# A gated cross-attention and expert block: layer norm of the next batch's rows taken one head slot later

## The chip, the cores and the metric

The kernel runs on one core of one Trainium2 chip. The metric is device time in microseconds (us) of one execution. Engines are named as in the profile: PE is TensorE's matmul, PEld its weight load, DVE is VectorE, ACT is ScalarE, POOL is GpSimd and SP is SyncE, which issues most of the DMAs here.

## What is computed

```python
def _layernorm(x, axis=-1, eps=1e-05):
    m = jnp.mean(x, axis=axis, keepdims=True)
    v = jnp.var(x, axis=axis, keepdims=True)
    return (x - m) / jnp.sqrt(v + eps)

# x: (4, 512, 512), ctx_2048: (4, 1024, 512), 16 heads of 128
x = x + tanh(g_xattn[0]) * xattn(_layernorm(x), ctx_2048, Wq, Wk, Wv, Wo)
x = x + tanh(g_ffn[0]) * moe(_layernorm(x), router_gate, expert_gate_up, expert_down)
```

The cross-attention is the usual one: q from the normalized rows of x, k and v from the context, softmax over 1024 keys, then Wo. The change touches only the first layer norm, and of it only where its instructions stand. The second line (eight experts, two of them per token) is a stage of its own, behind the attention, and is not touched.

## The kernel before, in words

**Slots.** The attention works through 4 batches of 16 heads, 64 heads in all. Each head has a slot n, and r = n % 16 is the head within its batch. In a slot the engines work on several heads at once: scores and exponentials of head n, products with V of head n - 1, the output projection of head n - 2, and the projections k, q and v for head n + 1. STEPS (lines 177 to 181) gives one order of steps for a slot, and every engine goes through this same list and issues, in that order, its own part of each step. An engine's queue is strictly in order, so a wait of one step holds back everything of later steps on that engine.

**The steps that matter here**, in the order of the list: "s" 0 and 1 (scores of a 128-row tile on PE; DVE then takes the row maxima, line 569), "e" 0 and 1 (ACT's exponential), "o" 0 (output projection; DVE adds it into acc, line 604), "k" 0 (first half of the next head's keys: PE projects, ACT writes kT_first_hi, DVE writes kT_first_lo, line 544), "s" 2 and 3 with "o" 1 and 2, "p" 0 to 3 (the turned probabilities: ACT writes pT_hi from the buffer called moved, DVE writes pT_lo of the even ones and POOL that of the odd ones), "t" 0 (DVE turns a block of probabilities), "k" 1 (kT_second_hi and kT_second_lo), "o" 3, "v" 0 and "v" 1 (two tiles of the values), then the products with V, "q" 0 and "v" 2 and 3. Each value is split into a high and a low part, and each product is three matmuls (products, lines 17 to 23).

**What PE waits for.** The projections k, q and v share two PSUM banks in turn. A projection may start when DVE has written the low part of the one two before it (wait_for_bank, line 650): "v" 0 waits for kT_first_lo, and "v" 1 for kT_second_lo. "s" 2 waits for exponential 0, "s" 3 for exponential 1.

**Heads at the start.** Slot 0 has neither "p", "pv" nor "o", and slot 1 has no "o", as there is no head that far back.

**Preparation of the next batch.** While batch b - 1 runs, batch b (1, 2 and 3) is made ready. PREPARATION (line 202) names, by r, steps that are put ahead of a step of the list. Before the change: in slot r = 1 the statistics (ln_stats: BATCH_NORM_STATS2 of four row tiles, line 611, two ahead of "k" 0 and two ahead of "q" 0, and ln_aggr, line 616, ahead of "v" 2), in r = 2 the square root (ln_std, on ACT, line 517), its reciprocal (line 620) and the first two normalized row tiles (ln_rows, line 625), in r = 3 the other two. All of it but ln_std is DVE's.

**SP's queue.** In each slot SP issues the weight loads of the next head, the load of Wo's rows (waits for a step in the middle of the slot), the 16 DMAs of moved (they wait for the last "p" of the slot, so they go out near its end and land in the next slot), and then load_pieces (line 337): in r = 0 the load of the next batch's x into stage[:, 2] (line 348, 1024 KB), in r = 0 to 7 four pieces of the context, and in r = 3 the store of the normalized rows to the DRAM buffer xn_rows (line 359, 1024 KB) behind a wait for xn_ready. In r = 8 to 11 the rows come back from xn_rows in another order (line 365), behind a wait for that store. In slots 17, 33 and 49 (r = 1) SP also stores acc and loads the next batch's x into it, with a wait between the two, ahead of the DMAs of moved (lines 374 to 382).

The DVE side of the first moved step, and the store:

```python
elif kind == "ln_stats":
    dve.wait_ge(x_loaded, 16 * (b + 1))
    for t in i:
        nc.vector.bn_stats(ln_stats[:, t], xn[:, t]).then_inc(ln_stats_ready, 1)

if r == 3:
    sp.wait_ge(xn_ready, QT * (b + 1))
    if b > 1:
        sp.wait_ge(pieces_loaded[2], 16 * PIECES * KT * (b - 1))
    sp.dma_start(xn_v, xn).then_inc(xn_stored, 16)
```

Of the kernel before, what the change touches and what calls it, by code (L numbers as in the profile page):

```python
# [25 lines left out]
def attention(nc, x, ctx_in, g_xattn, wq, wk, wv, wo, x2):  # L26
# [42 lines left out]
    with ExitStack() as stack:  # L69
        def sb(name, shape, dt=F32):  # L70
            return stack.enter_context(nc.sbuf_tensor(name, shape, dt))

        def halves(name, shape):
            return sb(name + "_hi", shape, F32R), sb(name + "_lo", shape, F32R)
# [4 lines left out]
        def sem(name):  # L79
# [10 lines left out]
        ln_stats = sb("ln_stats", [P, QT, 6])  # L90
        ln_mv = sb("ln_mv", [P, QT, 2])
        ln_std = sb("ln_std", [P, QT])
        ln_rstd = sb("ln_rstd", [P, QT])
# [11 lines left out]
        v = halves("v", [P, 2, ST, PAIR])  # L105
# [94 lines left out]
        LOW_ON_POOL = (0, 1, 8, 9, 4, 5, 10, 11)  # L200

        PREPARATION = {
            1: [(("k", 0), [("ln_stats", (0, 1))]), (("q", 0), [("ln_stats", (2, 3))]), (("v", 2), [("ln_aggr", 0)])],
            2: [(("q", 0), [("ln_std", 0)]), (("v", 2), [("ln_rstd", 0), ("ln_rows", (0, 1))])],
            3: [(("k", 0), [("ln_rows", (2, 3))])],
            **{9 + part: [(("k", 0), [("flip", part)])] for part in range(5)},
            14: [(("k", 0), [("flip", 5)]), (("t", 0), [("high", 0), ("high", 1), ("high", 2), ("low", 0), ("low", 1)]),
                 (("q", 0), [("high", 3), ("low", 2)]), (("v", 2), [("high", 8), ("low", 3), ("low", 8)]),
# [43 lines left out]
        def next_batch(n):  # L252

            return n // H + 1 if 0 <= n < (B - 1) * H else None
# [50 lines left out]
        def _(sp):  # L305
# [31 lines left out]
            def load_pieces(n):  # L337

                b, r = next_batch(n), n % H
                if r in (0, 4):  # L340

                    if b == 1:
                        sp.wait_ge(fill_done, FILLS)
                    else:
                        sp.wait_ge(conv_low_dve, len(LOW_ON_DVE) * (b - 1))
                        sp.wait_ge(conv_low_pool, len(LOW_ON_POOL) * (b - 1))
                if r == 0:
                    sp.dma_start(xn, x_v[b]).then_inc(x_loaded, 16)
                if r < 2 * PIECES:
                    half, c = r // PIECES, r % PIECES  # L350
                    with nc.allow_non_contiguous_dma(reason="blocks of 32 columns"):
                        for k in range(KT):
                            sp.dma_start(stage[32 * c:32 * (c + 1), half, k].rearrange("p (a i) -> p a i", i=32),
                                         ctx_pieces[b, half, c, k]).then_inc(pieces_loaded[half], 16)
                if r == 3:
                    sp.wait_ge(xn_ready, QT * (b + 1))
                    if b > 1:
                        sp.wait_ge(pieces_loaded[2], 16 * PIECES * KT * (b - 1))
                    sp.dma_start(xn_v, xn).then_inc(xn_stored, 16)
                if 2 * PIECES <= r < 3 * PIECES:  # L360
                    c = r % PIECES
                    sp.wait_ge(xn_stored, 16 * b)
                    with nc.allow_non_contiguous_dma(reason="blocks of 32 columns"):
                        for k in range(KT):
                            sp.dma_start(stage[32 * c:32 * (c + 1), 2, k].rearrange("p (a i) -> p a i", i=32),
                                         xn_pieces[c, k]).then_inc(pieces_loaded[2], 16)

            def slot(n, ring):

                if filling(n):  # L370
                    first_loads()
                load_weights(n + 1)
                load_wo(n)
                if n >= H and n % H == LOOKBACK - 1:
                    stored = n // H - 1

                    sp.wait_ge(out_bank_free, 1 + QT * H * (stored + 1))
                    sp.dma_start(x2_v[stored], acc[:]).then_inc(acc_moved, 16)
                    if stored < B - 1:

                        sp.wait_ge(acc_moved, 16 * (2 * stored + 2))
                        sp.dma_start(acc[:], x_v[stored + 1]).then_inc(acc_moved, 16)
                if has(n, 0, N - 1):
                    if n == 0:
                        sp.wait_ge(blocks_done, QT)
                    else:


                        sp.wait_ge(pT_low[1], ST // 2 * n)
                    for a in range(NB):  # L390
                        for c in range(NB):
                            sp.dma_start(moved[BLK * c:BLK * (c + 1), a],
                                         blocks[BLK * a:BLK * (a + 1), c]).then_inc(blocks_moved, 16)
                if next_batch(n) is not None:
                    load_pieces(n)
# [1053 lines left out]
def flamingo_block(nc, x, ctx_2048, g_xattn, g_ffn, wq, wk, wv, wo, router, gate_up, down, out):  # L1449
    B, S, D = x.shape  # L1450
    sums = nc.dram_tensor("sums", [B * S + 2 * P, D], F32, kind="Internal").ap()
    x2 = sums[0:B * S].rearrange("(b s) d -> b s d", b=B)
    attention(nc, x, ctx_2048, g_xattn, wq, wk, wv, wo, x2)
    experts(nc, x2, sums, g_ffn, router, gate_up, down, out)
# [24 lines left out]
```

## Time and profile before

| | us |
|---|---|
| median of 3 runs | 2203.88 |
| the three runs | 2203.88, 2203.98, 2199.91 |
| the profiled execution, its own time | 2200.57 |
| its span, first to last instruction | 2198.7 |
| of the span: first slot 0 at | 35.65 |

Positions in the trace are us from the span's start. In this text a slot begins where DVE begins its first row maximum (line 569) of that head, and lasts until the next slot begins. In a row of the timeline the two first numbers are start and duration, and the brackets hold the idle time of the engine just before the instruction, with what ended it. "x2" means two instructions merged in one row. A row of the windows view has the stretch, its length, and then the busy time (and number of instructions) of PE, PEld, DVE, ACT and POOL, the granted TensorE clock as a share of full speed, the mean busy share of the DMA engines and GB/s.

### The profile page before, as it was taken

Reading aid. Unit: us, or ns where it says so; the run is one execution under the profiler, and the core shown is the slowest. Engines: PE = TensorE matmul, PEld = TensorE weight load, DVE = VectorE, ACT = ScalarE, POOL = GpSimd, SP = SyncE. Lnnn points to the kernel's source line nnn. Section 1 sums busy time; section 2 is a strip of 40 time slices with the busy share of each in tenths; the row PEclk is TensorE's granted clock in tenths of the full one; section 3 lists DMA queues with packets and bytes.
Section 4 is the critical chain, followed back from the end, with each engine's and each line's share of the span. In section 5 each row is a group of like instructions: output and inputs, shape, how many; then the busy total and the mean of one; then the engine's idle time right before and its main releaser. Section 6 shows DMA issues by size and latency. Waiting matters only on the chain. (4 is left out here: it accounts for less than half of the span.)

```text
span 2198.7 us, 29442 instructions
## 1 busy us (share of the span) xinstructions
PE 2071.1 (94%) x10526; PEld 1753.1 (80%) x10526; DVE 1461.1 (66%) x2118; ACT 1097.2 (50%) x1993; POOL 812.5 (37%) x562
## 2 busy tenths in 40 slices
PE   8899999998999999999999999999999996749995
PEld 6788888887888888878888888888888884737774
DVE  5676677776766777867667777677666665773331
ACT  4455555554555555645555556555555553423332
POOL 1333333453333333523333334333333332154553
PEclk9999999999999999999999999999999998559998
DMA  4565555445565555456655554454444442734666
GB/s 138 135 144 125 124 121 124 116 115 145 126 143 122 122 120 120 105 131 163 144 125 125 125 120 116 110 147 112 112 114 113 113 94 91 239 106 90 107 107 142
DMA packets 248720, 274.33 MB, mean 125 GB/s; under 512 B 100728, under 2 KB 182648, under 8 KB 248512
## 3 DMA queue, kind: packets, MB, share of 16 engines
q1 hardware_dynamic: 238544, 247.64, 45.8%
q0 software_dynamic: 9888, 24.81, 5.9%
q8 instruction: 86, 1.41, 0.3%
q14 instruction: 58, 0.48, 0.1%
q10 hardware_dynamic: 144, 0.00, 0.0%
HBM read 118.40 MB, written 26.02 MB: 66 GB/s over the span
## 5 line engine op out<-in xcount | busy, mean ns | idle before, releaser
L410 POOL TENSOR_TENSOR pT_lo<-moved,pT_hi 128x512 fp32r<-128x512 f32 x252 | 326.5, 1307 | 651.5 <-ACT pT_hi L445 612.1
L481 ACT ACTIVATE probs<-ps_scores,neg_max 128x1024 f32<-128x1024 f32 x252 | 281.4, 1117 | 143.3 <-DVE neg_max L569 115.1
L569 DVE TENSOR_REDUCE neg_max<-ps_scores 128x1 f32<-128x1024 f32 x256 | 313.3, 1224 | 35.2 <-PE ps_scores L23 24.3
L576 DVE STREAM_TRANSPOSE blocks<-probs 128x1024 f32<-128x1024 f32 x252 | 311.4, 1236 | 0.0
L21 PE MATMUL ps_proj<-wvp_hi,ctxT_hi 128*128 128x256 f32 x1024 | 291.6, 285 | 13.4 <-DVE kT_second_lo L544 8.4
L445 ACT ACTIVATE pT_hi<-moved 128x512 fp32r<-128x512 f32 x504 | 276.9, 625 | 40.3 <-DMA moved<-blocks 35.7
L22 PE MATMUL ps_proj<-wvp_lo,ctxT_hi 128*128 128x256 f32 x1024 | 290.8, 284 | 0.0
L23 PE MATMUL ps_proj<-wvp_hi,ctxT_lo 128*128 128x256 f32 x1024 | 290.7, 284 | 0.0
L544 DVE TENSOR_TENSOR v_lo<-ps_proj,v_hi 128x256 fp32r<-128x256 f32 x256 | 106.1, 415 | 175.7 <-ACT v_hi L445 174.8
L21 PEld LDWEIGHTS ps_proj<-wvp_hi,ctxT_hi 128*128 128x128 f32 x1024 | 196.7, 192 | 24.7 <-DVE kT_second_lo L544 8.2
L21 PE MATMUL ps_proj<-ctxT_hi,wqk_hi 128*128 128x512 f32 x512 | 202.5, 396 | 1.9 <-DVE ctxT_lo L544 1.9
L21 PE MATMUL ps_oT<-pT_hi,v_hi 128*128 128x512 f32 x512 | 201.6, 394 | 2.7 <-DVE pT_lo L544 2.5
L22 PEld LDWEIGHTS ps_proj<-wvp_lo,ctxT_hi 128*128 128x128 f32 x1024 | 196.9, 192 | 7.3
L23 PE MATMUL ps_proj<-ctxT_hi,wqk_lo 128*128 128x512 f32 x512 | 201.6, 394 | 0.0
L22 PE MATMUL ps_proj<-ctxT_lo,wqk_hi 128*128 128x512 f32 x512 | 201.2, 393 | 0.0
L22 PE MATMUL ps_oT<-pT_lo,v_hi 128*128 128x512 f32 x512 | 201.0, 393 | 0.0
L23 PE MATMUL ps_oT<-pT_hi,v_lo 128*128 128x512 f32 x512 | 199.4, 390 | 0.0
L410 POOL TENSOR_TENSOR woh_lo<-wo_raw,woh_hi 128x512 fp32r<-128x512 f32 x64 | 83.4, 1304 | 312.8 <-ACT woh_hi L445 312.8
L410 POOL TENSOR_TENSOR wqk_lo<-wqk_raw,wqk_hi 128x1024 fp32r<-128x1024 f32 (+1 forms) x64 | 153.5, 2399 | 121.2 <-ACT wqk_hi L445 121.2
L23 PEld LDWEIGHTS ps_proj<-wvp_hi,ctxT_lo 128*128 128x128 f32 x1024 | 196.8, 192 | 0.0
L445 ACT ACTIVATE v_hi<-ps_proj 128x256 fp32r<-128x256 f32 x256 | 97.7, 381 | 181.7 <-PE ps_proj L23 181.7
L544 DVE TENSOR_TENSOR pT_lo<-moved,pT_hi 128x512 fp32r<-128x512 f32 x252 | 182.0, 742 | 8.4 <-ACT pT_hi L445 5.8
(220 smaller groups left out, 4403.0 us busy)
## 6 DMA issues: line engine op xcount, KB each, us to landing
moved<-blocks SPq DMA_DIRECT2D x1008, 128.0 KB, 2.4
wqk_raw<-in_L_xattn_Wk_dram SPq DMA_DIRECT2D x64, 256.0 KB, 3.4
wqk_raw<-in_L_xattn_Wq_dram SPq DMA_DIRECT2D x64, 256.0 KB, 3.2
wv_raw<-in_L_xattn_Wv_dram SPq DMA_DIRECT2D x32, 512.0 KB, 5.1
wo_raw<-in_L_xattn_Wo_dram SPq DMA_DIRECT2D x64, 256.0 KB, 2.6
w_raw<-_ffn_expert_gate_up_dram SPq DMA_DIRECT2D x32, 256.0 KB, 3.8
stage<-in_ctx_dram SPq DMA_DIRECT2D x96, 64.0 KB, 2.5
stage<-in_x_dram SPq DMA_DIRECT2D x4, 1024.0 KB, 6.2
```

Source lines behind the costliest of these rows:

```text
L21: pe.matmul(out, s_high, m_high, start=first, stop=False)
L22: pe.matmul(out, s_high, m_low, start=False, stop=False)
L23: return pe.matmul(out, s_low, m_high, start=False, stop=last)
L410: nc.gpsimd.tensor_tensor(out, whole, high.bitcast(F32), ALU.subtract).then_inc(ready, 1)
L445: nc.scalar.activation(out, in_, ACT.Copy, scale=scale).then_inc(ready, 1)
L481: nc.scalar.activation(probs[:, i % 2] if n < N - 1 else last_probs[:, i], ps_scores[i % 2][:], ACT.Exp, bias=neg_max[:, ring, i:i + 1], a ...
L544: nc.vector.tensor_tensor(out, whole, high.bitcast(F32), ALU.subtract).then_inc(ready, 1)
L569: nc.vector.tensor_reduce(neg_max[:, ring, i:i + 1], ps_scores[i % 2][:], AX_X, ALU.max, negate=True).then_inc(max_ready, 1)
L576: nc.vector.transpose(blocks[:, :, i].rearrange("p c k j -> p k c j"), probs[:, i % 2].rearrange("p (k c j) -> p k c j", c=NB, j=BLK)).the ...
```

## The change

The three entries of PREPARATION for slots r = 1, 2 and 3 stand in r = 2, 3 and 4, ahead of the same steps as before, and SP's store of the normalized rows stands in r = 4. The load of x stays in r = 0.

```diff
         PREPARATION = {
-            1: [(("k", 0), [("ln_stats", (0, 1))]), (("q", 0), [("ln_stats", (2, 3))]), (("v", 2), [("ln_aggr", 0)])],
-            2: [(("q", 0), [("ln_std", 0)]), (("v", 2), [("ln_rstd", 0), ("ln_rows", (0, 1))])],
-            3: [(("k", 0), [("ln_rows", (2, 3))])],
+            2: [(("k", 0), [("ln_stats", (0, 1))]), (("q", 0), [("ln_stats", (2, 3))]), (("v", 2), [("ln_aggr", 0)])],
+            3: [(("q", 0), [("ln_std", 0)]), (("v", 2), [("ln_rstd", 0), ("ln_rows", (0, 1))])],
+            4: [(("k", 0), [("ln_rows", (2, 3))])],
             **{9 + part: [(("k", 0), [("flip", part)])] for part in range(5)},
...
-                if r == 3:
+                if r == 4:
                     sp.wait_ge(xn_ready, QT * (b + 1))
```

## Rows read from the trace of the kernel before

**Rows 1.** The page, busy time of each engine over the whole span.
```profile
PE 2071.1 (94%) x10526; PEld 1753.1 (80%) x10526; DVE 1461.1 (66%) x2118; ACT 1097.2 (50%) x1993; POOL 812.5 (37%) x562
```

**Rows 2.** The windows view, one row for each of slots 1, 2, 17, 18, 33, 34, 50.
```profile
55.66:90.52 34.86, 28.29 (x133) 24.16 (x132) 19.11 (x30) 14.36 (x26) 11.14 (x7) 0.85 0.60 139
90.52:118.35 27.83, 27.83 (x145) 23.69 (x144) 22.30 (x29) 16.73 (x30) 9.04 (x6) 1.00 0.55 130
...
510.09:545.88 35.79, 30.29 (x145) 25.46 (x144) 21.86 (x35) 14.12 (x26) 11.21 (x7) 0.90 0.61 158
545.88:575.07 29.19, 28.06 (x145) 23.75 (x144) 24.15 (x29) 16.84 (x30) 9.51 (x6) 1.00 0.68 149
...
966.87:1002.88 36.01, 30.64 (x145) 25.72 (x144) 21.85 (x35) 14.19 (x26) 11.17 (x7) 0.91 0.59 156
1002.88:1031.21 28.33, 28.07 (x145) 23.74 (x144) 23.29 (x30) 16.85 (x30) 9.97 (x6) 1.00 0.66 144
...
1450.90:1480.15 29.25, 28.10 (x145) 23.75 (x144) 20.02 (x26) 15.11 (x27) 9.26 (x6) 1.00 0.66 157
```

**Rows 3.** Line 611 (ln_stats): what its engine waited for, us and times.
```profile
  DMA stage<-in_x_dram: 22.5, 3
```

**Rows 4.** Timeline of slot 1 (55.66 to 90.52), ACT, PE and DVE.
```profile
63.52 2.19 ACT L445 ACTIVATE pT_hi<-moved 128x512 fp32r<-128x512 f32 x4 [3.19 <-DMA moved<-blocks]
...
64.75 0.39 PE L23 MATMUL ps_proj<-ctxT_hi,wqk_lo 128*128 128x512 f32 x1
...
67.53 1.28 DVE L611 BATCH_NORM_STATS2 ln_stats<-stage 128x6 f32<-128x512 f32 x2 [9.28 <-DMA stage<-in_x_dram]
...
69.45 0.58 PE L21 MATMUL ps_proj<-wvp_hi,ctxT_hi 128*128 128x256 f32 x1 [4.31 <-DVE kT_first_lo L544]
```

**Rows 5.** Timeline of slot 17, DVE and PE.
```profile
519.99 1.29 DVE L611 BATCH_NORM_STATS2 ln_stats<-stage 128x6 f32<-128x512 f32 x2 [6.66 <-DMA stage<-in_x_dram]
...
523.72 0.80 PE L21 MATMUL ps_out<-woh_hi,oT_hi 128*128 128x512 f32 x1 [5.50 <-DVE acc L604]
```

**Rows 6.** Timeline of slot 50 (from 1450.90), by engine; last, DVE in slot 18.
```profile
1461.08 2.20 ACT L445 ACTIVATE pT_hi<-moved 128x512 fp32r<-128x512 f32 x4 [4.82 <-DMA moved<-blocks]
...
1462.31 2.98 POOL L410 TENSOR_TENSOR pT_lo<-moved,pT_hi 128x512 fp32r<-128x512 f32 x2 [14.39 <-ACT pT_hi L445]
...
1462.79 1.37 DVE L544 TENSOR_TENSOR pT_lo<-moved,pT_hi 128x512 fp32r<-128x512 f32 x1 [0.35 <-ACT pT_hi L445]
...
1465.24 0.65 DVE L544 TENSOR_TENSOR kT_second_lo<-ps_proj,kT_second_hi 128x512 fp32r<-128x512 f32 x1
...
1463.20 0.28 PE L21 MATMUL ps_proj<-wvp_hi,ctxT_hi 128*128 128x256 f32 x1
...
1465.94 0.39 PE L21 MATMUL ps_proj<-wvp_hi,ctxT_hi 128*128 128x256 f32 x1 [1.15 <-DVE kT_second_lo L544]
...
555.84 3.25 DVE L544 TENSOR_TENSOR pT_lo<-moved,pT_hi 128x512 fp32r<-128x512 f32 x2
```

**Rows 7.** The start of the program: a pause of PE, and the window around it.
```profile
11.97 0.50 PE L21 MATMUL ps_proj<-ctxT_hi,wqk_hi 128*128 128x512 f32 x1 [1.93 <-DVE ctxT_lo L544]
...
10.00:16.90 6.90, 4.66 (x15) 3.27 (x15) 5.98 (x15) 4.74 (x7) 3.66 (x2) 0.75 1.07 371
```

**Rows 8.** Timeline of slot 2, DVE, then ACT.
```profile
95.91 0.69 DVE L544 TENSOR_TENSOR kT_first_lo<-ps_proj,kT_first_hi 128x512 fp32r<-128x512 f32 x1 [2.15 <-ACT kT_first_hi L445]
...
111.98 0.69 DVE L561 SCALAR_TENSOR_TENSOR qT_lo<-ps_proj,qT_hi 128x512 fp32r<-128x512 f32 x1 [1.64 <-ACT qT_hi L445]
...
112.79 3.08 DVE L625 TENSOR_SCALAR stage<-stage,ln_mv,ln_rstd 128x512 f32<-128x512 f32 x2
...
109.47 1.28 ACT L517 ACT_TABLE_LOAD   x1
...
111.35 0.60 ACT L445 ACTIVATE qT_hi<-ps_proj 128x512 fp32r<-128x512 f32 x1 [0.29 <-PE ps_proj L23]
```

**Rows 9.** The page, section 6: the store of the normalized rows, KB and us to landing.
```profile
xn_rows<-stage SPq DMA_DIRECT2D x3, 1024.0 KB, 5.5
```

## The prediction

> **What bounds the kernel now.** I read the page first, for which engine could be the bound: PE is busy 94% of the span and no other engine over 80% [rows 1]. A mean over unlike stages does not say what one slot waits for, so I cut the trace into slots with the windows view, and this is the view to look at longest [rows 2]. Slot 2 is the usual case: 27.83 us long and PE busy for all of it. Slots 1, 17 and 33, the three with r = 1 in which statistics are taken, are 34.86, 35.79 and 36.01 us long, and PE is busy in only 28.29, 30.29 and 30.64 of that. Their granted clock is lower too, 0.85 to 0.91 of full speed, where the usual slot has 1.00.
>
> Then I asked for what line 611 waited: DVE stood idle 22.5 us in three places until the load of x landed [rows 3]. Last, the timeline ties this to PE. In slot 1 DVE was idle for 9.28 us when the load released it at 67.53; behind the statistics in its queue stands kT_first_lo, and PE waited 4.31 us for that [rows 4]. In slot 17 the same wait of 6.66 us on DVE becomes a pause of 5.50 us on PE, through the row maxima and acc updates queued behind [rows 5]. So in these three slots the bound is not PE but a 1 MB load that was issued at the end of the slot before, and the wait is on the path that sets the end, since every later slot is PE from end to end.
>
> **What the change removes.** Slots 17 and 33 hold the full set of a regular slot's steps, so without the wait they should take slot 2's 27.83 us: 35.79 - 27.83 = 7.96 and 36.01 - 27.83 = 8.18 us saved [rows 2]. That includes the lower clock: the pause in slot 17 was 5.50, the rest is TensorE at its 1.2 GHz level after it.
>
> Slot 1 needs its own sum, as it has no "o" steps. PE began its last matmul of "k" 1 at 64.75 [rows 4]; in slots without a pause 512-column matmuls follow at about 0.23 us (slot 2's 27.83 us divided by its 120 such matmuls, two of 256 columns counted as one), so "v" 0 could begin at 64.98, which is 9.32 after the slot's start. In slot 50 "v" 0 begins at 1463.20, 12.30 after its start [rows 6]. Slot 1 can therefore be 2.98 shorter than 27.83: 24.85 us, if nothing else is late. But something is. Its turned probabilities arrive late: ACT starts pT_hi at 63.52 after waiting for moved [rows 4], 7.86 into the slot, and that transfer is issued in slot 0, so the change leaves it alone. Slot 50 shows what follows such an arrival: from ACT's start at 1461.08 to the end of kT_second_lo at 1465.24 + 0.65 = 1465.89 are 4.81 us [rows 6]. Slot 50 paid 29.25 - 27.83 = 1.42 for an end 14.99 into the slot, so 13.57 is free, and in slot 1, 2.98 earlier, 10.59 is. There kT_second_lo would end at 63.52 + 4.81 = 68.33, 12.67 into the slot: **a new pause, this time before "v" 1, that costs 2.1 us**. What was late behind x is late behind moved.
>
> Does that pause lower the clock? Nearest rows: slot 50's pause reads 1.15 in its row and the slot kept 1.00 [rows 2, 6]; a pause of 1.93 at the start of the program stands in a window with clock 0.75 [rows 7]. Slot 50 lost 1.42 where its row reads 1.15, so mine would read about 1.8, nearer to 1.93, and I take a fall. Its price from that window: 6.90 x (1 - 0.75) / 0.5 = 3.45 us at the 1.2 GHz level, of which half, 1.7, is lost. Slot 1: 24.85 + 2.1 + 1.7 = 28.7, saved **6.2** (between 10.0 with no pause and 5.3 with DVE's pair as in slot 18, next part).
>
> **What POOL can add in slot 1.** DVE and POOL write their pT_lo at the same time there. In slot 50 DVE's second one took 1.37, with POOL's two running from 1462.31 to 1465.29, while an undisturbed one of this size takes 0.69 as kT_first_lo does; in slot 18 a pair took 3.25, where slot 50's took 0.69 + 0.35 + 1.37 = 2.4 [rows 6, 8]. I take slot 50's; slot 18's is the upper bound, 0.8 more. The Trainium skill, page "SBUF — State Buffer", section "Who interferes with whom", says that a VectorE instruction with two SBUF inputs and a GpSimd instruction that reads SBUF exclude each other for a whole instruction, the first to start going first. The 1.37 agrees. By that rule alone the order at 64 us is open, and the sum lies anywhere up to those 0.8 us.
>
> **What it adds and moves.** Per batch these instructions go to the next slot, three times over.
> - Statistics ahead of "k" 0, 2 x 0.64 = 1.28 [rows 4]: DVE is idle 2.15 there in slot 2, waiting for ACT's kT_first_hi [rows 8]. Cost nothing. The x load has landed by then: at 67.53, and slot 2 starts after 82. Without that cover it would be 1.28 per batch, 3.8 in all.
> - Statistics ahead of "q" 0, another 1.28: idle 1.64 there [rows 8]; and ln_aggr, on 128x6 elements, comes behind it ahead of "v" 2. Nothing; 1.28 without cover.
> - ln_std with its table load, 1.28 and a root of 128x4 elements on ACT, now in slot 3: in slot 2 it left ACT 0.29 idle before qT_hi [rows 8]. Slot 3 has the same list of steps around "q" 0, so it fits again. Uncovered: about 1.5 per batch.
> - The row tiles, 3.08 for the first two [rows 8] beside POOL's split of the weights, now in slot 3 with the same POOL step at the same place. Slot 2 stayed at 27.83 with them. The other two, ahead of "k" 0 in slot 4, fit into the same 2.15.
> - In SP's queue the store passes one slot's issues: the load of Wo's rows, 16 DMAs of moved, four context pieces and the weight loads. It lands 5.5 us after issue [rows 9] and is wanted in r = 8, three slots on. Its wait for the rows ends before SP gets there, since SP comes behind moved at the slot's end and the rows are done ahead of "k" 0. Nothing is queued behind it that is due at once.
> - POOL's queue holds none of the moved steps.
>
> **Slots 18 and 34** already lose 1.36 and 0.50 [rows 2], as slot 50 (1.42) does without any preparation: SP's swap of acc in the slot before makes moved late. A DVE that is late there would be hit by an added 1.28. But the statistics stand ahead of "k" 0, before moved is needed, in the 2.15 of idle time, so I leave both as they are: 0 change, between -1.9 (both free) and +1.0 (both as slot 50).
>
> **The sum.** 6.2 + 7.96 + 8.18 = 22.3 us. The profiled execution took 2200.57, of which the span is 2198.7: 2200.6 - 22.3 = 2178.3. It lies 3.3 below the median of the three runs (2203.88), and by the median it is 2181.6. I put the forecast between them, **2180.0**. No change means within 0.2% of 2203.88, 4.4 us, about what a measurement of this kernel can tell.
>
> **The rivals.**
> - *Slot 1 loses less* (0.22): the pause is there but the clock stays up, gain 24.0, or DVE wins the order against POOL and the pause shrinks, gain up to 26.1: 2174.5 to 2179. For: the fall at 11.97 came when PE had hardly begun, slot 50's did not fall. Against: 1.8 is nearer to 1.93.
> - *POOL first* (0.08): DVE waits out both of POOL's pT_lo in slot 1, 0.8 less gained, 2181. For: slot 18's 3.25. The Trainium skill's "SBUF — State Buffer", same section, makes this order as good as the other.
> - *The swap takes over* (0.12): in slots 17 and 33, now 8 us shorter, SP's swap of acc and the DMAs of moved run later against the slot, and slots 18 and 34 get slot 50's loss plus a fall of the clock each, up to 1.0 + 2 x 1.7 = 4.4: 2184 to 2186. For: slot 50. Against: its clock stayed at 1.00.
> - *The wait only moves* (0.03): x is still not there in slot 2, gain under 4.4, 2200 to 2204. Against: 15 us of room.
> - *The new places cover nothing* (0.03), the one that ends slower: were the moved work exposed on DVE and ACT in slots 2 to 4, per batch 2 x 1.28 + 2 x 3.08 on DVE (the last two tiles at most like the first two) and 2 x 1.28 on ACT (the table for the exponential comes back again), 11.3, three times 33.8 against 22.3: 2200.6 + 11.5 = 2212.1. It decides from about two thirds exposed on. Against: slots 2 and 18 carry most of this work now, and slot 2 is 27.83.
>
> **How the numbers follow.** The forecast has 0.52. Range: from 2178.3 less 4.7 (no pause in slot 1, slots 18 and 34 a little better) to 2181.6 plus 6.4 (POOL first and the swap), 2173.5 to 2188.0; it leaves out the last two rivals and the tails. Faster: all but those two, 0.94; same 0.03; slower 0.03.
>
> **What would show it.** Line 611 should have no idle time behind x. Slots 17 and 33 should be 27.8 with PE busy throughout at clock 1.00, slot 1 some 27 to 29 with its one pause ended by kT_second_lo and not kT_first_lo, slots 2 to 4, 19, 20, 35 and 36 at 27.83. It is wrong if any of slots 2 to 4 grows by over 1 us, if slots 17 or 33 keep more than 2 us over 27.83, or if slot 1 shows no pause.

## The result, and the profile after

The changed kernel took 2178.12 us (median of 4, 2177.65 to 2182.03) against 2202.08 for the kernel before (median of 4); the ratio is 0.9895, interval 0.9878 to 0.9913. The forecast was 2180.0.

The windows view of the changed kernel, slot by slot: slots 1, 2, 3, 4, 17, 18, 33, 34, 50, and last everything from slot 62 on. The columns are those of [rows 2].

```profile
56.42:84.88 28.46, 26.66 (x133) 22.84 (x132) 17.94 (x23) 14.49 (x26) 11.61 (x7) 0.94 0.73 171
84.88:112.70 27.82, 27.82 (x145) 23.69 (x144) 21.94 (x34) 15.10 (x27) 8.83 (x6) 1.00 0.53 129
112.70:140.53 27.83, 27.83 (x145) 23.69 (x144) 22.30 (x29) 16.84 (x29) 11.45 (x7) 1.00 0.50 114
140.53:168.36 27.83, 27.83 (x145) 23.69 (x144) 20.18 (x28) 15.51 (x28) 8.83 (x6) 1.00 0.55 133
504.65:532.49 27.84, 27.84 (x145) 23.69 (x144) 19.28 (x27) 14.22 (x26) 11.24 (x7) 1.00 0.77 201
532.49:561.92 29.43, 28.07 (x145) 23.74 (x144) 24.04 (x34) 15.21 (x27) 9.30 (x6) 1.00 0.70 149
953.63:981.46 27.83, 27.83 (x145) 23.69 (x144) 19.27 (x26) 14.27 (x26) 11.22 (x7) 1.00 0.74 202
981.46:1010.91 29.45, 28.09 (x145) 23.75 (x144) 24.04 (x35) 15.22 (x27) 9.28 (x6) 1.00 0.64 143
1430.68:1459.02 28.34, 28.09 (x145) 23.75 (x144) 19.95 (x26) 15.21 (x27) 9.32 (x6) 1.00 0.64 153
1765.18:2180.12 414.94, 318.71 (x1508) 262.99 (x1506) 197.08 (x417) 145.22 (x287) 153.19 (x131) 0.82 0.51 123
```

Against [rows 2]: slots 17 and 33 have become regular, with PE busy from end to end at clock 1.00, 7.95 and 8.18 us shorter. Slot 1 is 6.40 shorter. Slots 2, 3 and 4, which took over the work, stay at 27.83, and so do 19, 20, 35 and 36. Slots 18 and 34 are 0.24 and 1.12 longer, slot 50, where nothing was changed, 0.91 shorter. From the start of slot 0 to the start of slot 62 the trace lost 21.9 us (1786.27 - 35.65 = 1750.62 before, 1765.18 - 36.46 = 1728.72 after).

The profiled execution itself took 2182.03, the longest of the four; the others have no profile. Against the profile before, it is longer where the change does not reach: the part before slot 0 took 0.8 more, and the part from slot 62 on took 414.94 where it was

```profile
1786.27:2198.70 412.43, 320.23 (x1508) 264.59 (x1506) 196.43 (x417) 145.17 (x287) 153.20 (x131) 0.82 0.52 123
```

before (the windows view of the kernel before), 2.5 us more with the same instructions and the same clock. Over the eleven profiles of this case, that part took 411.1 to 415.2 us. So a single profiled span says less here than the sum over the slots.

Line 611 in the changed kernel: what its engine waited for. The list under "sat idle" is empty, where [rows 3] has 22.5 us.

```profile
L611 DVE BATCH_NORM_STATS2 ln_stats<-stage x16: 670/676/685, 12.3 to 1003.4; 128x6 f32<-128x512 f32 x16
its engine sat idle before it (us, times) until:
who waited for it (us, times):
```

The timeline of the changed kernel, by engine: slot 1 (from 56.42) on ACT, POOL, DVE and PE; then DVE in slot 2, and ACT and DVE in slot 3.

```profile
64.27 2.20 ACT L445 ACTIVATE pT_hi<-moved 128x512 fp32r<-128x512 f32 x4 [3.17 <-DMA moved<-blocks]
...
65.50 2.96 POOL L410 TENSOR_TENSOR pT_lo<-moved,pT_hi 128x512 fp32r<-128x512 f32 x2 [6.66 <-ACT pT_hi L445]
...
65.98 1.36 DVE L544 TENSOR_TENSOR pT_lo<-moved,pT_hi 128x512 fp32r<-128x512 f32 x1 [0.35 <-ACT pT_hi L445]
...
68.42 0.65 DVE L544 TENSOR_TENSOR kT_second_lo<-ps_proj,kT_second_hi 128x512 fp32r<-128x512 f32 x1
...
69.12 0.39 PE L21 MATMUL ps_proj<-wvp_hi,ctxT_hi 128*128 128x256 f32 x1 [1.80 <-DVE kT_second_lo L544]
...
88.04 1.28 DVE L611 BATCH_NORM_STATS2 ln_stats<-stage 128x6 f32<-128x512 f32 x2
90.27 0.69 DVE L544 TENSOR_TENSOR kT_first_lo<-ps_proj,kT_first_hi 128x512 fp32r<-128x512 f32 x1 [0.95 <-ACT kT_first_hi L445]
...
133.53 0.60 ACT L445 ACTIVATE qT_hi<-ps_proj 128x512 fp32r<-128x512 f32 x1 [0.30 <-PE ps_proj L23]
...
134.97 3.09 DVE L625 TENSOR_SCALAR stage<-stage,ln_mv,ln_rstd 128x512 f32<-128x512 f32 x2
```

Slot 1 repeats slot 50 row by row [rows 6]: ACT starts pT_hi late because of moved, DVE's second pT_lo takes 1.36 beside POOL's two (1.37 there), and kT_second_lo ends 69.07 - 64.27 = 4.80 after ACT's start (4.81 there). PE pauses 1.80 us before "v" 1. In slot 2 the statistics fill 1.28 of DVE's idle time ahead of kT_first_lo: 2.15 before [rows 8], 0.95 now, and kT_first_lo comes 5.39 us into the slot in both. In slot 3 the root leaves ACT 0.30 idle and the row tiles take 3.09, as in slot 2 before.

### The profile page after: what moved, and what is told of

Its sections match the earlier page's. It is cut to its first block and busy times, and to the rows that moved or that the text cites. A ratio compares the mean times of both kernels' runs of the same rounds, so it can differ in the third digit from the quotient of the medians.

```text
span 2180.1 us, 29442 instructions
## 1 busy us (share of the span) xinstructions
PE 2063.0 (95%) x10526; PEld 1746.4 (80%) x10526; DVE 1464.8 (67%) x2118; ACT 1097.0 (50%) x1993; POOL 812.6 (37%) x562
```

## The experiments

The theory: DVE waited for the load of x, PE behind DVE, and the whole gain is that this wait is gone. Rivals: the gain needs the later places of the other steps or of the store; or statistics in slot r = 1 cost time whenever x lands. Times of one group stand beside runs of the kernel before on the same chip, and ratios are to those.

**1. Statistics in the old slot, but later in it.** The rest as before the change.

```diff
-            1: [(("k", 0), [("ln_stats", (0, 1))]), (("q", 0), [("ln_stats", (2, 3))]), (("v", 2), [("ln_aggr", 0)])],
+            1: [(("q", 0), [("ln_stats", (0, 1))]), (("v", 2), [("ln_stats", (2, 3)), ("ln_aggr", 0)])],
```

> The kernel before, with the statistics left in slot r = 1 but later in it: two row tiles ahead of q 0, two and the aggregation ahead of v 2; roots, rows and store as before. Theory (the gain is the wait for the load of x, and nothing else): as the changed kernel, 2178 us, slots 17 and 33 at 27.83 and slot 1 at about 28.5 with a pause of 1.8 before v 1. Rival (the gain needs the later places of the root, the rows or the store): 2195 to 2202, with slots 2 and 3 no shorter but slots 1, 17 and 33 still over 30.

2177.75 us, ratio 0.9903 (0.9886 to 0.992). Line 611 has no idle time before it. Slots 1, 17 and 33 in the windows view:

```profile
55.57:84.09 28.52, 26.65 (x133) 22.95 (x132) 20.31 (x30) 14.43 (x26) 11.64 (x7) 0.94 0.74 171
503.77:531.60 27.83, 27.83 (x145) 23.70 (x144) 22.04 (x34) 14.19 (x26) 11.22 (x7) 1.00 0.75 202
951.69:979.52 27.83, 27.83 (x145) 23.70 (x144) 22.29 (x34) 14.27 (x26) 11.22 (x7) 1.00 0.73 198
```

The full gain with every step in its old slot. What mattered was getting the first two statistics from behind "o" 0 to a place at which x has landed; a whole slot later was more than it took.

**2. The store alone moved.** The kernel before with only this:

```diff
-                if r == 3:
+                if r == 4:
```

> The kernel before with the store of the normalized rows alone moved to r = 4. Theory: 2202 us, slots 1, 17 and 33 at 34.9, 35.8 and 36.0 as before. Rival (the store's 1 MB in slot 4 collides with weight loads and part of the gain is its move): 2190 or less.

2200.99 us, ratio 1.0002 (0.9992 to 1.0011). What line 611 waited for:

```profile
  DMA stage<-in_x_dram: 22.2, 3
```

Nothing is gained by the store's move.

**3. The store put back.** The changed kernel with `r == 3` again for the store.

> The changed kernel with the store back in r = 3. SP comes to it in slot 4 at about 5.7 us, the last rows are done at about 4.2 us, so it should hardly wait. Theory: 2178 us, slots 4, 20 and 36 at 27.83. Rival (the store has to move along, else SP stands and weights and moved come late): slots 4, 20, 36 or those behind them longer by 1 us or more, 2181 or more.

2177.54 us, ratio 0.9898 (0.9881 to 0.9914). Slots 1 and 4 in the windows view:

```profile
55.96:83.00 27.04, 25.12 (x133) 21.57 (x132) 17.44 (x23) 14.13 (x26) 11.66 (x7) 1.00 0.75 177
138.64:166.46 27.82, 27.82 (x145) 23.69 (x144) 20.19 (x28) 15.47 (x28) 8.84 (x6) 1.00 0.69 171
```

Slot 4 is regular: SP reaches the store 5.7 us into it and the rows are done at 4.2, so the store's move was neither needed nor harmful. With 1 and 2, the first rival is out. Slot 1 is worth a look: its pause was 1.92 us long and the clock stayed at 1.00, so the slot took 27.04 and not 28.46.

**4. The load of x earlier, nothing else moved.** The kernel before; in r = 0 SP issues the load behind the load of Wo's rows and ahead of the DMAs of moved.

```diff
                 load_wo(n)
+                load_next_x(n)
...
-                if r == 0:
-                    sp.dma_start(xn, x_v[b]).then_inc(x_loaded, 16)
```

> The kernel before with all preparation in its old place, but SP issues the load of x in r = 0 ahead of the 16 DMAs of moved, behind the load of Wo's rows. Theory (the distance from load to statistics is what counts): the wait of line 611 goes from 22.5 us to under 1, 2178 us, slots 17 and 33 at 27.83 and slot 1 at about 28.5. Rival (statistics ahead of k 0 in slot 1 cost time on DVE by themselves): slots 17 and 33 at 29 or more, 2181 or more.

2177.47 us, ratio 0.9893 (0.9877 to 0.991). Slots 1, 17 and 33:

```profile
56.94:83.89 26.95, 25.11 (x133) 21.57 (x132) 20.10 (x31) 14.11 (x26) 11.65 (x7) 1.00 0.61 138
503.79:531.61 27.82, 27.82 (x145) 23.70 (x144) 21.94 (x34) 14.27 (x26) 11.21 (x7) 1.00 0.61 162
951.82:979.64 27.82, 27.82 (x145) 23.70 (x144) 21.95 (x34) 14.26 (x26) 11.23 (x7) 1.00 0.62 164
```

The statistics stand in their first place, ahead of "k" 0 of slot 1, DVE has no idle time before them, and they cost nothing there. The second rival is out.

**5. The load of x one slot later as well.** The changed kernel, with load and statistics as close to each other as before the change.

```diff
-                if r == 0:
+                if r == 1:
                     sp.dma_start(xn, x_v[b]).then_inc(x_loaded, 16)
```

> The changed kernel with the load of x one slot later too, in r = 1, so that load and statistics stand again as close as before the change. Theory (the distance is what counts, not the place of the statistics): the wait of line 611 comes back, 20 us or more in three times, slots 2, 18 and 34 grow to 35 to 37 with a lower clock in them, slots 1, 17 and 33 stay at 27 to 28.5 and 27.83, and the time is 2200 to 2206 us. Rival (the statistics in r = 1 were the trouble, whenever x lands): 2180 or less.

2205.09 us, ratio 1.0004 (0.9993 to 1.0014): the gain is gone. What line 611 waited for:

```profile
  DMA stage<-in_x_dram: 23.9, 3
```

Slots 2, 17, 18, 33 and 34:

```profile
84.73:119.98 35.25, 30.54 (x145) 25.62 (x144) 21.84 (x34) 15.02 (x27) 8.80 (x6) 0.90 0.56 132
512.08:539.91 27.83, 27.83 (x145) 23.69 (x144) 19.27 (x27) 14.25 (x26) 11.23 (x7) 1.00 0.63 163
539.91:577.44 37.53, 30.49 (x145) 25.60 (x144) 21.84 (x34) 15.13 (x27) 8.79 (x6) 0.86 0.63 146
969.19:997.01 27.82, 27.82 (x145) 23.69 (x144) 19.28 (x27) 14.28 (x26) 11.22 (x7) 1.00 0.62 160
997.01:1035.57 38.56, 29.84 (x145) 25.14 (x144) 21.84 (x35) 15.12 (x27) 8.76 (x6) 0.87 0.59 142
```

The long slots have moved along with the load, to 2, 18 and 34. Slots 18 and 34 came out longer than was expected, 37.53 and 38.56 against 35 to 37. With 4 and 5 together the distance from load to statistics is shown to be the cause, from both sides.

**6. DVE's order where moved is late.** What remains in slots 1, 18, 34 and 50? In the changed kernel, DVE alone takes two steps ahead there:

```diff
+                if n == 1 or (n > H and n % H == 2 and n < N - 1):
+                    ahead = [("t", 0), ("k", 1)]
+                    steps = [s for s in steps if s not in ahead]
+                    place = steps.index(("p", 0))
+                    steps[place:place] = ahead
```

> The changed kernel; in slots 1, 18, 34 and 50, where moved lands late, DVE alone takes t 0 and k 1 ahead of its p 0 and p 2. Theory (the pause left in slot 1, and the loss in 18, 34 and 50, come from kT_second_lo standing in DVE's queue behind pT_lo, which waits for moved and for POOL): pause in slot 1 from 1.8 to under 0.8 with the clock kept, slot 1 at 25 to 25.6; slots 18, 34 and 50 from 28.3 to 29.5 down to 27.83 to 28.1; in all 4 to 7 us less than the changed kernel, 2172 us. Rival (moved itself is what these slots wait for, and the values or products then wait for pT_lo instead): the loss shows before pv 0 or v 2 and the time stays within 1.5 us of the changed kernel.

2174.74 us, ratio 0.9869 (0.9853 to 0.9886); the changed kernel beside it 2179.40, so 4.7 less. Slots 1, 18, 19, 34 and 35:

```profile
56.01:81.59 25.58, 25.11 (x133) 21.59 (x132) 16.93 (x22) 14.16 (x26) 11.62 (x7) 1.00 0.79 181
529.18:557.01 27.83, 27.83 (x145) 23.70 (x144) 21.75 (x34) 15.24 (x27) 8.94 (x6) 1.00 0.70 153
557.01:585.28 28.27, 28.07 (x145) 23.76 (x144) 23.22 (x29) 16.84 (x29) 11.45 (x7) 1.00 0.52 117
976.95:1004.78 27.83, 27.83 (x145) 23.71 (x144) 21.75 (x34) 15.23 (x27) 8.93 (x6) 1.00 0.69 146
1004.78:1033.43 28.65, 28.08 (x145) 23.77 (x144) 23.60 (x30) 16.85 (x29) 11.90 (x7) 1.00 0.54 125
```

So the loss was kT_second_lo standing behind pT_lo: slot 1 falls to 25.58 and slots 18 and 34 become regular. But slots 19 and 35, regular in the changed kernel, now lose 0.44 and 0.82: slot 18 ends sooner, but the DMAs of moved do not go out sooner by as much. They wait for POOL's last pT_lo of the slot, which now ends 6.0 us before the end of slot 18 instead of 6.6, and the lateness meets the next slot. That was not foreseen.

**7. The swap of acc earlier.** The changed kernel; SP stores acc before it loads Wo's rows, in slots 17, 33 and 49.

```diff
-                load_wo(n)
-                if n >= H and n % H == LOOKBACK - 1:
+                swap = n >= H and n % H == LOOKBACK - 1
+                if swap:
                     stored = n // H - 1
...
                     sp.dma_start(x2_v[stored], acc[:]).then_inc(acc_moved, 16)
+                load_wo(n)
+                if swap:
                     if stored < B - 1:
```

> The changed kernel; in slots 17, 33 and 49 SP issues the store of acc ahead of the load of Wo's rows instead of behind it, so the swap starts about 1.8 us earlier. Theory (slots 18, 34 and 50 are late because the load of acc runs beside the DMAs of moved): ACT's pT_hi in them starts about 1 us or more earlier than 8.4 to 10.2 us into the slot, and each loses 0.5 or less, 0.5 to 2.5 us in all, 2176 us. Rival (moved lands late there for another reason): these slots stay at 28.3 to 29.5.

2177.36 us, ratio 0.9883 (0.9866 to 0.9899), 2.0 less than the changed kernel beside it. The two ranges overlap (2175.31 to 2179.14 against 2177.31 to 2180.75), so the slots have to carry this reading. Its timeline on SP in slot 17, and ACT's first pT_hi in slot 18 (from 532.18):

```profile
518.17 0.37 SPq L378 DMA_DIRECT2D sums<-acc  x1
...
522.54 0.37 SPq L384 DMA_DIRECT2D acc<-in_x_dram  x1
525.56 10.03 SPq L394 DMA_DIRECT2D moved<-blocks  x16
...
537.49 2.20 ACT L447 ACTIVATE pT_hi<-moved 128x512 fp32r<-128x512 f32 x4
```

In the changed kernel the same rows of the timeline are

```profile
520.67 0.43 SPq L378 DMA_DIRECT2D sums<-acc  x1
525.77 0.37 SPq L382 DMA_DIRECT2D acc<-in_x_dram  x1
526.18 10.49 SPq L392 DMA_DIRECT2D moved<-blocks  x16
...
541.16 2.20 ACT L445 ACTIVATE pT_hi<-moved 128x512 fp32r<-128x512 f32 x4 [3.31 <-DMA moved<-blocks]
```

The load of acc now has 3.0 us before the first DMA of moved instead of none. Those DMAs go out at nearly the same point of the slot (21.2 and 21.5 us into it), yet ACT starts 5.3 instead of 8.7 us into slot 18. All three slots, 18, 34 and 50, took 27.81 to 27.84: the loss was the 1 MB load running beside the DMAs of moved, more than their late issue.

**8. Both cures.** The swap of 7 in all three slots, and DVE's order of 6 in slot 1 alone.

> The changed kernel with SP's store of acc ahead of the load of Wo's rows (slots 17, 33, 49) and, in slot 1 alone, DVE's t 0 and k 1 ahead of its p 0 and p 2. Theory (two separate causes, each with its own cure): slot 1 at 25.6 with a pause of about 0.5 and no fall of the clock, slots 18, 34 and 50 at 27.8, slots 19 and 35 at 27.8 as well; 4.4 to 6.5 us less than the changed kernel, 2173 us. Rival (the cures share their gain): no better than the better of the two, 2175 to 2177 us.

2173.22 us, ratio 0.9859 (0.9842 to 0.9875). Slots 1, 18, 19 and 35:

```profile
55.84:81.50 25.66, 25.13 (x133) 21.59 (x132) 16.95 (x23) 14.16 (x26) 11.60 (x7) 1.00 0.80 180
529.03:556.86 27.83, 27.83 (x145) 23.71 (x144) 21.95 (x34) 15.22 (x27) 8.82 (x6) 1.00 0.56 133
556.86:584.70 27.84, 27.84 (x145) 23.71 (x144) 22.34 (x30) 16.84 (x29) 11.43 (x7) 1.00 0.49 113
1004.27:1032.11 27.84, 27.84 (x145) 23.71 (x144) 22.49 (x30) 16.85 (x29) 11.43 (x7) 1.00 0.54 124
```

That is 6.2 less than the changed kernel in the group before (2179.40). Nothing is handed on to slots 19 and 35. The two cures add up because they act in different slots here; in slots 18, 34 and 50, where 6 and 7 each were enough, they break the same chain at two places. By the intervals this version is faster than the kernel before and the changed one (ratio 0.9859, 0.9842 to 0.9875, against 0.9895, 0.9878 to 0.9913). From experiment 6 (0.9853 to 0.9886) the times do not tell it apart; only slots 19 and 35 do.

**The changed kernel once more**, beside 6 and 7.

> The changed kernel as it is, beside the others on the same chip. Both theories: 2178 us, slots 17 and 33 at 27.83, a pause of 1.8 in slot 1. Open is only the clock after that pause: slot 1 is 28.5 where it falls and 27.0 where it does not.

2179.40 us, ratio 0.9892 (0.9876 to 0.9909). Slot 1:

```profile
56.29:83.21 26.92, 25.10 (x133) 21.58 (x132) 17.41 (x22) 14.11 (x26) 11.65 (x7) 1.00 0.76 178
```

The same kernel, a pause of 1.82 instead of 1.80, and no fall of the clock: 26.92 instead of 28.46.

## Why the prediction was right, and where it was not

- **The wait for x as the whole gain**: shown. Slots 17 and 33 gave 7.95 and 8.18, as forecast. Experiments 1 and 4 get the gain without the move, 5 loses it with the move.
- **What bounds the rest**: that every later slot is PE from end to end was too wide. Slots 14, 15, 30, 31, 46 and 47 took 28.6 to 29.3 before, beside 18, 34 and 50. The change does not reach those six (none moved by more than 0.22), so the sum does not suffer.
- **Slot 1's base and its new pause**: 24.85 + 2.1 = 26.95 was forecast without a fall of the clock; the executions without one took 26.92, 26.95 and 27.04. The pause was ended by kT_second_lo, as said, and experiment 6 shows why it is there. But a wait at this place was not new: in slot 1 of the kernel before, PE waited 2.26 us more for kT_second_lo after its 4.31 for kT_first_lo, as all of DVE's steps came after the statistics.
- **The fall of the clock in slot 1**: it came in the profiled execution, and cost 28.46 - 26.92 = 1.5, forecast 1.7. But the step that led to it, that a pause of 1.8 is nearer to one of 1.93 that fell than to one of 1.15 that did not, failed; that 28.46 is so near the forecast 28.7 is luck. Of seven executions, of six kernels, whose slot 1 paused alike, those with 1.80, 1.85, 1.86 and 1.87 fell (the changed kernel, 5, 7, 1) and those with 1.82, 1.84 and 1.92 did not (the changed kernel again, 4, 3). At this length the pause alone does not decide. The Trainium skill, page "TensorE: Matmul & The Clock Gate", section "What's actually happening", says that the chip's look at PE's activity is not aligned to the kernel's start, and that runs differ for that reason; the runs agree, as the same kernel did both and as the clock fell 0.83, 0.15, 1.19 and 0.32 us after the end of the pause in the four. No run here sets that alignment on purpose, so as a cause it is argued and not shown.
- **The moved work costs nothing**: right for slots 2 to 4, all at 27.83, with the idle times of [rows 8] used up as worked out.
- **POOL's order**: DVE waited out one of POOL's pT_lo in slot 1 (1.36), as in slot 50, and not both. The Trainium skill's "SBUF — State Buffer", section "Who interferes with whom", rules that the later of the two waits for the end of the other's instruction; 1.36 against 0.69 undisturbed agrees with one such wait.
- **Slots 18 and 34 unchanged**: off. They were 1.36 longer together, outside the +1.0 given as the bound. It is not the moved statistics: with the old places (experiment 2) the two took 28.33 and 29.34, and the changed kernel again took 29.45 and 28.33. DVE came to its first pT_lo 9.96 us into these slots with either places. What the traces show to differ is whether POOL starts its own first pT_lo ahead of that point. The timeline of slot 34 on DVE and POOL has, in the kernel before and then in the changed one:

```profile
1012.84 2.38 DVE L544 TENSOR_TENSOR pT_lo<-moved,pT_hi 128x512 fp32r<-128x512 f32 x2
1012.91 3.46 POOL L410 TENSOR_TENSOR pT_lo<-moved,pT_hi 128x512 fp32r<-128x512 f32 x2 [13.00 <-ACT pT_hi L445]
...
991.37 3.00 POOL L410 TENSOR_TENSOR pT_lo<-moved,pT_hi 128x512 fp32r<-128x512 f32 x2 [12.89 <-ACT pT_hi L445]
991.42 3.50 DVE L544 TENSOR_TENSOR pT_lo<-moved,pT_hi 128x512 fp32r<-128x512 f32 x2
```

  Before, DVE started 0.07 us ahead and its pair took 2.38, as it waited out one of POOL's; in the changed kernel POOL started 0.05 us ahead, and DVE waited out both. Of the 14 slots 18 and 34 in the profiles of the kernel before, the changed kernel (twice) and experiments 1 to 4, the six in which POOL was ahead by 0.05 us or more took 29.2 to 29.5 and the other eight 28.3. So the prediction had the right mechanism under *POOL first*, but priced it for slot 1 alone, at 0.8, where it did not come. Slot 18 had it before and after, slot 34 only in the changed kernel, for 1.1 us. The bound was taken from slot 50, where DVE was ahead.
- **The sum**: 22.3 forecast, 21.9 measured between the starts of slots 0 and 62. That the two are so close is in part luck: slots 18 and 34 lost 1.36, slot 50 gained 0.91, and the clock fell in this execution. The median fell by more, 24.0, but medians of the kernel before moved between 2200.84 and 2203.51 over the groups of runs, and the ratio's interval, 0.9878 to 0.9913, stands for 19 to 27 us.
- **The rivals**: *the wait only moves* and *the new places cover nothing* did not happen; experiment 5 is what the first of them looks like. *Slot 1 loses less*, with the clock kept, is what three of the seven executions did, so 0.22 was low; the median of 2178.12 lies in its band too, and runs that spread over 4.4 us cannot tell its 1.5 us from the forecast. *The swap takes over* did not: no slot of 18, 34 and 50 fell in clock.

## What to carry to other kernels

When the engine that bounds a kernel is idle in few places, find the in-order queue that the wait stands in: here a 1.28 us statistic waited for a load at the head of DVE's queue, and all that PE needed stood behind it. Moving the waiting step, issuing its load earlier, or only putting it behind the urgent steps of the same slot gave the same 1%, so choose the one that leaves the least coupling. And cost what is next in line: of the 10 us that slot 1 could have given, 2.1 to 3.6 went to a transfer that had been hidden behind the first wait.

## What had not been expected of the hardware

- A pause of PE of 1.80 to 1.92 us was followed by a fall of the granted clock in four of seven executions, and lasted no longer where it was. The slot then took 28.5 instead of 27.0.
- A 1 MB load from DRAM issued just ahead of 16 transfers within the chip made the step that needs them start 8.7 instead of 5.3 us into the slot; with 3.0 us of lead (experiment 7) ACT no longer waited for them in slot 18, and 0.38 and 1.01 us in slots 34 and 50, at no cost.
- Transfers that landed slightly later made a slot shorter: in slot 34 ACT started 8.68 us into the slot in the changed kernel and 8.80 before, POOL started ahead of DVE in the first and behind it in the second, and the slot took 29.45 and 28.33.
